# Sort stage of a graph network kernel: placing half without a loop, roots on ScalarE and VectorE

## The edit

In placing, every engine's blocks are written out instead of looped, with block numbers as constants. VectorE's two ranks of a tile stand directly ahead of its two selections, where all eight ranks of a block stood ahead of all selections; offset and statistics of the nodes come between the one-hots and these pairs. The rank's keys and the sent rows are read from `payload` directly, without the copies `key_now` and `cargo`. In both halves the root is a Sqrt on ScalarE and a reciprocal on VectorE; normalisation comes two blocks after the load instead of one, the stores three instead of two; in counting the offset follows the one-hots.

```diff
+def all_blocks(blocks, body, unroll):
+    for b in range(blocks):
+        body(b, b % unroll, b // unroll)
...
-            run_blocks(sp, EDGE_BLOCKS, placing, 4)
-            finish_nodes(store_x, 2)
+            all_blocks(EDGE_BLOCKS, placing, 4)
+            finish_nodes(store_x, 3)
...
             def find_offset(m, q, t):
-                dve.wait_ge(rstd_done, m + 1)
+                dve.wait_ge(root_done, m + 1)
                 if later(m, 4):
                     dve.wait_ge(xn_done, m - 3)
+                dve.reciprocal(rstd[:, q, :], root[:, q, :]).then_inc(rstd_done, 1)
+                dve.wait_ge(rstd_done, m + 1)
                 dve.scalar_tensor_tensor(offset[:, q, :], mv[:, q, :, 0], -1.0, rstd[:, q, :], ALU.mult, ALU.mult).then_inc(offset_done, 1)
...
             def counting(b, s, turn):
+                two_slots(count)(b, s, turn)
                 beside(find_offset, 1, False)(b, s, turn)
-                two_slots(count)(b, s, turn)
                 beside(statistics, 0, False)(b, s, turn)
...
-                dve.tensor_copy(key_now[w][:, s, :], k.payload[w][:, bass.ds(b * TB, TB), 0]).then_inc(keys_staged[w], 1)
...
             def place_block(b, s4, turn4):
                 s, turn = s4 % 2, turn4 * 2 + s4 // 2
-                beside(find_offset, 1, True)(b, s4, turn4)
                 for w in BOTH:
                     prepare(w, b, s, turn)
+                beside(find_offset, 1, True)(b, s4, turn4)
+                beside(statistics, 0, True)(b, s4, turn4)
                 for w in BOTH:
-                    rank_block(w, b, s, turn)
-                    if later(b, 1):
-                        dve.wait_ge(found_ok[w], b * TB)
-                beside(statistics, 0, True)(b, s4, turn4)
+                    dve.wait_ge(rows_in[w][s], turn * 16 + 16)
+                    if later(b):
+                        dve.wait_ge(place_ready[w], b - 1)
                 for j in range(TB):
                     for w in BOTH:
+                        if later(b, 1):
+                            dve.wait_ge(ranked[w], b * TB + j - 3)
+                        dve.scalar_tensor_tensor(junk2[:, w, j, :], key_row[w][:, s, j * P:(j + 1) * P], k.payload[w][:, b * TB + j, 0:1], k.before[:, :],
+                                                 ALU.is_equal, ALU.mult, accum_out=rank[w][:, s, j:j + 1]).then_inc(ranked[w], 1)
+                    for w in BOTH:
                         dve.wait_ge(looked[w], b * TB + (j + 1))
...
-                    dve.tensor_copy(cargo[w][:, s, :, :], k.payload[w][:, bass.ds(b * TB, TB), :]).then_inc(cargo_ready[w], 1)
-            run_blocks(dve, EDGE_BLOCKS, place_block, 4)
+            all_blocks(EDGE_BLOCKS, place_block, 4)
...
-            run_blocks(pe, EDGE_BLOCKS, place_block)
+            all_blocks(EDGE_BLOCKS, place_block, 2)
...
+            def find_root(m, q, t):
+                act.wait_ge(aggr_done, m * TB + TB)
+                if later(m, 4):
+                    act.wait_ge(rstd_done, m - 3)
+                act.activation(root[:, q, :], mv[:, q, :, 1], ACT.Sqrt, bias=k.eps[:, 0:1]).then_inc(root_done, 1)
...
-                    beside(normalise(j), 1, True)(b, s, turn)
-                beside(keep_nv, 0, True)(b, s, turn)
-            run_blocks(act, EDGE_BLOCKS, keep, 4)
+                    if j == 1:
+                        beside(find_root, 0, True)(b, s, turn)
+                        beside(keep_nv, 0, True)(b, s, turn)
+                    beside(normalise(j), 2, True)(b, s, turn)
+            all_blocks(EDGE_BLOCKS, keep, 4)
...
-            def rstd_of(m, q, t):
...
-                pool.tensor_tensor(rstd[:, q, :], shifted[:, q, :], k.neg_half[:, :], ALU.pow).then_inc(rstd_done, 1)
-            run_blocks(pool, EDGE_BLOCKS, beside(rstd_of, 0, False), 4)
...
-                                                in_=cargo[w][:, s, j, :], in_offset=None).then_inc(sent[w][s], 16)
-            run_blocks(pool, EDGE_BLOCKS, placing, 4)
+                                                in_=k.payload[w][:, b * TB + j, :], in_offset=None).then_inc(sent[w][s], 16)
+            all_blocks(EDGE_BLOCKS, send, 2)
```

More of the change, by code:

```diff
@@ L288, in sort_edges @@
         found, rank, place = pair("found", [P, 2, TB]), pair("rank", [P, 2, TB]), pair("place", [P, 2, TB], I32)
-        cargo, key_now = pair("cargo", [P, 2, TB, 4]), pair("key_now", [P, 2, TB])
         xv, tail = sb("xv", [P, 4, TB * XA]), sb("tail", [P, TB * XA])
@@ L292, in sort_edges @@
         stats, mv = sb("stats", [P, 4, TB, 6]), sb("mv", [P, 4, TB, 2])
-        shifted, rstd, offset = (sb(n, [P, 4, TB]) for n in ("shifted", "rstd", "offset"))
+        root, rstd, offset = (sb(n, [P, 4, TB]) for n in ("root", "rstd", "offset"))
         total = [ps(f"total{w}", [P, 512]) for w in BOTH]
@@ L304, in sort_edges @@
         rows_in = [[sem(f"rows_in{w}{s}") for s in range(2)] for w in BOTH]
-        keys_staged, ranked, cargo_ready = two("keys_staged"), two("ranked"), two("cargo_ready")
+        ranked, place_ready = two("ranked"), two("place_ready")
         sent = [[sem(f"sent{w}{s}") for s in range(2)] for w in BOTH]
@@ L308, in sort_edges @@
         x_in, stored = ([sem(f"{n}{q}") for q in range(4)] for n in ("x_in", "stored"))
-        stats_done, aggr_done, shift_done, rstd_done, offset_done, xn_done = (
-            sem(n) for n in ("stats_done", "aggr_done", "shift_done", "rstd_done", "offset_done", "xn_done"))
+        stats_done, aggr_done, root_done, rstd_done, offset_done, xn_done = (
+            sem(n) for n in ("stats_done", "aggr_done", "root_done", "rstd_done", "offset_done", "xn_done"))
         block = nc.Block()
@@ L367, in counting @@
                 beside(load_x, 0, False)(b, s, turn)
-                beside(store_x, 2, False)(b, s, turn)
+                beside(store_x, 3, False)(b, s, turn)
             def placing(b, s, turn):
@@ L372, in placing @@
                 beside(load_x, 0, True)(b, s, turn)
-                beside(store_x, 2, True)(b, s, turn)
+                beside(store_x, 3, True)(b, s, turn)
             run_blocks(sp, EDGE_BLOCKS, counting, 4)
-            run_blocks(sp, EDGE_BLOCKS, placing, 4)
-            finish_nodes(store_x, 2)
+            all_blocks(EDGE_BLOCKS, placing, 4)
+            finish_nodes(store_x, 3)
             for q in range(4):
@@ L400, in statistics @@
                 if later(m, 4):
-                    dve.wait_ge(xn_done, m - 3)
+                    dve.wait_ge(root_done, m - 3)
+                    dve.wait_ge(offset_done, m - 3)
                 dve.wait_ge(stats_done, m * TB + TB)
@@ L455, in prepare @@
                 make_onehots(dve, w, b, s, onehots2[w])
-                dve.tensor_copy(key_now[w][:, s, :], k.payload[w][:, bass.ds(b * TB, TB), 0]).then_inc(keys_staged[w], 1)
-            def rank_block(w, b, s, turn):
-                dve.wait_ge(keys_staged[w], b + 1)
-                dve.wait_ge(rows_in[w][s], turn * 16 + 16)
-                if later(b, 1):
[L463 to L467, removed]
             def place_block(b, s4, turn4):
                 s, turn = s4 % 2, turn4 * 2 + s4 // 2
-                beside(find_offset, 1, True)(b, s4, turn4)
                 for w in BOTH:
                     prepare(w, b, s, turn)
+                beside(find_offset, 1, True)(b, s4, turn4)
+                beside(statistics, 0, True)(b, s4, turn4)
                 for w in BOTH:
-                    rank_block(w, b, s, turn)
-                    if later(b, 1):
-                        dve.wait_ge(found_ok[w], b * TB)
-                beside(statistics, 0, True)(b, s4, turn4)
+                    dve.wait_ge(rows_in[w][s], turn * 16 + 16)
+                    if later(b):
+                        dve.wait_ge(place_ready[w], b - 1)
                 for j in range(TB):
                     for w in BOTH:
+                        if later(b, 1):
[3 more added lines that the diff above has]
+                    for w in BOTH:
                         dve.wait_ge(looked[w], b * TB + (j + 1))
+                        if later(b, 1):
+                            dve.wait_ge(found_ok[w], b * TB + j - 3)
                         dve.scalar_tensor_tensor(junk[:, w, j, :], look[w][:, j % 2, 0:NCOL], 1.0, oh_col[w][:, s, j, :],
@@ L489, in place_block @@
                     dve.wait_ge(ranked[w], b * TB + TB)
-                    dve.scalar_tensor_tensor(place[w][:, s, :], found[w][:, s, :], 1.0, rank[w][:, s, :], ALU.add, ALU.add).then_inc(cargo_ready[w], 1)
-                    dve.tensor_copy(cargo[w][:, s, :, :], k.payload[w][:, bass.ds(b * TB, TB), :]).then_inc(cargo_ready[w], 1)
-            run_blocks(dve, EDGE_BLOCKS, place_block, 4)
+                    dve.scalar_tensor_tensor(place[w][:, s, :], found[w][:, s, :], 1.0, rank[w][:, s, :], ALU.add, ALU.add).then_inc(place_ready[w], 1)
+            all_blocks(EDGE_BLOCKS, place_block, 4)
             finish_nodes(find_offset, 1)
@@ L556, in counting @@
                 for j in range(TB):
```

(22 more changed lines are left out.)

## The computation

```python
def _layernorm(x, axis=-1, eps=1e-05):
    m = jnp.mean(x, axis=axis, keepdims=True)
    v = jnp.var(x, axis=axis, keepdims=True)
    return (x - m) / jnp.sqrt(v + eps)
...
    edge_index = jnp.stack([src, dst])
    x = _layernorm(x + _L0_gnn_ref(x, edge_index, node_vec, ...), axis=-1)   # sums over edges by src
    x = _layernorm(x + _L1_gnn_ref(x, edge_index, edge_weight1, ...), axis=-1)  # sums over edges by dst
    x = _layernorm(x + _L2_gnn_ref(x, edge_index, ...), axis=-1)
    x = _layernorm(x + _L3_gnn_ref(x, ..., src, dst), axis=-1)
    return x
```

## The kernel as it stood

| | |
|---|---|
| median of 3 runs | 6804.9 us |
| profiled execution | 6806.7 us, span 6803.8 us |
| VectorE busy | 4579.1 us, 67% of the span |
| GpSimd busy | 4330.3 us, 64% |
| TensorE busy | 4433.1 us, 65% |
| ScalarE busy | 2862.1 us, 42% |
| first issue to last issue of the sends (GpSimd, L597) | 362.5 to 1042.9 us |

### Profiler output for the unedited kernel

One profiled execution on the slowest core, in us unless ns is written; L12 is line 12 of the kernel. 1 busy time (PEld: TensorE's weight loads), 2 busy tenths in 40 slices (PEclk: granted clock), 3 DMA queues, 4 the chain that ended last, 5 costly groups with the idle time before them and its releaser, 6 DMA issues. The chain is left out here.

```text
span 6803.8 us, 93827 instructions
## 1 busy us (share of the span) xinstructions
PE 4433.1 (65%) x17989; PEld 2613.9 (38%) x17989; DVE 4579.1 (67%) x13390; ACT 2862.1 (42%) x5929; POOL 4330.3 (64%) x4820
## 2 busy tenths in 40 slices
PE   4576663444388788855788878888866656655530
PEld 1133332333255455533455543333334444433320
DVE  6788885777644466689688868888853335556668
ACT  2244442444344334467333336666642223322237
POOL 1166665777677777733677755555557777777766
PEclk7588886777699999999899989999988778889975
DMA  3333334444377699899333322222246678889989
GB/s 116 130 99 95 92 96 131 137 137 137 102 208 209 191 283 279 251 354 373 109 85 85 85 65 81 82 81 82 83 143 207 203 241 278 280 272 321 324 289 340
DMA packets 900526, 1217.67 MB, mean 179 GB/s; under 512 B 125383, under 2 KB 532122, under 8 KB 900294
## 3 DMA queue, kind: packets, MB, share of 16 engines
q1 hardware_dynamic: 774130, 968.42, 45.1%
q0 software_dynamic: 122304, 245.49, 12.0%
q10 hardware_dynamic: 3910, 1.98, 0.1%
HBM read 789.45 MB, written 426.51 MB: 179 GB/s over the span
## 5 line engine op out<-in xcount | busy, mean ns | idle before, releaser
L1040 POOL DMA_INDIRECT pair<-sage_y,at_pair x588 | 581.1, 988 | 204.9 <-issue 168.4
L597 POOL DMA_INDIRECT sorted<-sort_cargo,sort_place x392 | 388.8, 992 | 218.6 <-issue 114.4
L1032 POOL DMA_INDIRECT sage_rows<-pair,at_other x392 | 394.3, 1006 | 131.7 <-issue 117.6
L1132 PE MATMUL sage_p_m<-sage_ut,all_w 128*128 128x512 f32 x588 | 370.5, 716 | 152.3 <-DVE sage_ot L1243 149.1
L1040 POOL DMA_INDIRECT pair<-conv_y,at_pair x392 | 380.1, 970 | 138.6 <-issue 113.7
L1161 ACT ACTIVATE sage_ut<-sage_p_t 128x512 f32<-128x512 f32 x294 | 175.9, 598 | 602.4 <-PE sage_p_t L1118 587.4
L1939 PE MATMUL ffn_p_f<-ffn_hidden,Wf 128*128 128x512 f32 x784 | 413.7, 619 | 0.0
L1930 PE MATMUL ffn_p_h<-ffn_xt,Wf 128*128 128x512 f32 x784 | 388.9, 598 | 2.4 <-ACT ffn_xt L1957 2.4
L530 PE MATMUL sort_look<-sort_base,sort_oh_turned 128*128 128x391 f32 x784 | 358.2, 586 | 9.6 <-DVE sort_junk L483 9.6
L1243 DVE TENSOR_SCALAR sage_ot<-sage_p_m,vec 128x512 f32<-128x512 f32 x196 | 146.1, 745 | 318.1 <-PE sage_p_m L1132 317.8
L1964 ACT ACTIVATE ffn_hidden<-ffn_p_h,vec 128x512 f32<-128x512 f32 x392 | 268.0, 684 | 214.9 <-PE ffn_p_h L1930 214.9
(11 more groups left out here) (318 smaller groups left out, 14569.3 us busy)
## 6 DMA issues: line engine op xcount, KB each, us to landing
sage_a<-pair SPq DMA_DIRECT2D x196, 512.0 KB
pair<-sage_yo SPq DMA_DIRECT2D x294, 256.0 KB, 4.0
pair<-layer_zeros SPq DMA_DIRECT2D x98, 512.0 KB
pair<-conv_yo SPq DMA_DIRECT2D x196, 256.0 KB, 3.9
conv_a<-pair SPq DMA_DIRECT2D x98, 512.0 KB
value_a<-pair SPq DMA_DIRECT2D x98, 512.0 KB
last_a<-pair SPq DMA_DIRECT2D x98, 512.0 KB
sage_same<-same SPq DMA_DIRECT2D x147, 256.0 KB
```

Of the source, the lines that this page charges most:

```text
L597: pool.indirect_dma_start(out=k.sorted_dram[w][:, :], out_offset=bass.IndirectOffsetOnAxis(ap=place[w][:, s, j:j + 1], axis=0), in_=cargo[ ...
L1032: pool.indirect_dma_start(out=rows[:, b % 4, j * W:(j + 1) * W], out_offset=None, in_=source[0:NPAD, :], in_offset=bass.IndirectOffsetOnAx ...
L1040: pool.indirect_dma_start(out=halves, out_offset=bass.IndirectOffsetOnAxis(ap=k.at_pair[:, t:t + 1], axis=0), in_=y[:, b % 4, j * D:(j + 1 ...
L1132: pe.matmul(p_m[0][:, :], k.W[f"fc{node[1]}1"] if gated else node[1], ut[:, q % 4, :], start=True, stop=True).then_inc(m0_done, 1)
```

## Measured

Faster: a run takes 2.3% less time than it did.

The kernel takes 6654.1 us, median of 4 runs (6651.7 to 6655.4), beside 6807.3 us before (4 runs): ratio 0.9774, 95% interval 0.9762 to 0.9786, 153 us less. The profiled execution took 6654.6 us, with a span of 6652.6 us.

What follows compares the result with a forecast made beforehand. VectorE, working in order, was taken to set placing's pace. Placing's 32 + 46 + 43 - 8 = 113 us plus counting's 55 us gave 168 us, 6804.9 to about 6637 us, range 6570 to 6715 us.

Steps and rivals of the forecast that it cites:

- Its premise: In the sort stage's placing, VectorE, working in order, sets the pace at 14.0 us a block; GpSimd's sends, 10.2 us, have slack.
- Counting: First half of the sort stage: the loop stays, the offset no longer waits for GpSimd's power; 55 us less.
- the offset's wait of 70.1 us for GpSimd's power: In counting: should vanish with the offset behind the one-hots and the root on ScalarE, less 8 us of reciprocals.
- loads would wait for a younger store: In counting: the store coming one block later makes loads wait for it and may return a few us.
- the reserve for it: In counting: a few us held back for loads waiting on a younger store, within the 55 us counted.
- Placing: Second half of the sort stage: 113 us less, from 14.0 to about 11.7 us a block.
- The loop's turn: In placing: VectorE's issue wait at the loop body's first instruction, 4.35 us each, goes; 43 us less.
- The selections' wait for TensorE's lookups: In placing: 46.2 us of VectorE waiting, most expected to be filled by the interleaved ranks; counted as 46 us less.
- The two copies: In placing: the copies from payload, 15.4 and 16.4 us, leave VectorE's path; 32 us less.
- The reciprocals: On VectorE: 49 times 167 ns come in, 8 us more in placing; counting's saving is likewise cut by 8 us.
- The way to slower: In placing: code without a loop waits 4.35 us for instructions in each of 49 blocks, 213 us more, near 6850; slower 0.04.
- the rest of the program keeps its time: Outside the first stage, the sorting and the layer norm beside it, the change alters no time.

## Looking back

### Why the prediction was right

The forecast was 6637 us, 168 us less than before; measured were 6654 us, 153 less. Its premise holds: in the sort stage VectorE, working in order, set the pace, and what the change gains are VectorE's own waits and its two copies. In placing its idle time fell from 113.3 to 28.3 us. Two parts, each undone alone, weigh about the same. One is in counting: VectorE now makes its one-hots before it asks for the root of the node block. With the power back on GpSimd (6636.9 us), putting the offset ahead of the one-hots again, and nothing else, cost 69.7 us, and the first block was placed at 361.1 us, as before the change. The other is the loop in placing: with both copies back (6665.7 us), putting the loops back as well cost 74.5 us.

That the two halves together come to 168.3 us, almost exactly the forecast 168, is partly luck: counting gave 8 us more than forecast and placing 8 us less.

- Counting, forecast 55 us less, measured 63.2. That the offset's wait of 70.1 us for GpSimd's power would go was right. Two reasons were given, the offset behind the one-hots and the root on ScalarE; the first alone was enough: with the power put back on GpSimd in both halves, but asked for behind the one-hots, the wait stayed away and the kernel took 6636.9 us, 17 us less than with ScalarE's root and VectorE's 98 reciprocals, 10.6 us of it up to the last placed block. Whether ScalarE's root would have been enough with the offset still ahead, no run shows. That loads would wait for a younger store was right too (84.3 us of SyncE's time), but VectorE's wait for loads stayed at 5.1 us, so the reserve for it was not needed.
- Placing, forecast 113 us less, measured 105.1. The loop's turn was priced at 43 us; writing out the old kernel's placing alone, without another change, shortened it by 39.6 us, and putting the loops back made VectorE wait 43.9 us in 11 turns. The selections' wait for TensorE's lookups was priced at 46 us; it went from 46.2 to 10.1 us. That not all of it goes is part of the miss. Taking away the loop alone first raises it to 61.4 us, so loop and order do not simply add, and their shares depend on which is undone first (the loops put back into the new order cost 72.2 us, the old order put back into code without loops 25.0 us). The later normalisation and stores, and the new place of the node work in placing, were not undone alone there.
- The two copies were the term priced too high: 32 us, from their busy time. Put back, they lengthened placing by 21.0 us: 13.4 us of busy time, 0.07 us a copy, and 7.6 us of idle time. A copy's row of 0.16 us overlaps the next instruction's, which starts 0.07 to 0.09 us after it; that distance is what the copy itself takes from the engine.
- The reciprocals were priced at 8 us in each half; with GpSimd's power in their place placing was 6.3 us and counting 4.3 us shorter.
- The way to slower, instruction waits in each block of written-out code, did not come: VectorE shows 0.8 us of issue waits in all of placing after the change, none over 0.3 us, and 43.9 us in 11 turns when the loops are put back. The Trainium skill, Runtime: NRT & Kernel Launch, section Instruction fetch mechanics, says that instructions are fetched ahead in sequence, and that a taken branch to a target outside the small buffered window waits for a fetch. The trace agrees with both halves of that by these numbers, though it does not show the fetch itself. VectorE's shorter loop in counting, which stays, waited only 3.3 us in 10 turns.

What did not hold is "the rest of the program keeps its time". The stage gave 168.3 us up to its last placed block, and 15 us of that are missing at the end. The stretch behind the last send took 5760.9 us before and 5778.2 us after, a few us each in several stages (first layer, feed-forward, last pass). In the six experiments, whose code there is the same, it lies between 5764.7 and 5776.3 us. Over the eight traces the first layer takes 758.3 to 763.7 us from its first gather to its last send, the feed-forward 922.7 to 927.5 us from its first to its last hidden activation, the last pass 214.6 to 219.8 us from its first to its last normalisation; the changed kernel has the highest figure in each, and no part that was undone moves them in step. That the code of the sort shifts these stages was not tested, and one profile of each kernel does not tell it from their own scatter (the four runs of the kernel before spread over 13 us); this stays open.

### What to carry to other kernels

On an engine that works in order and sets the pace, look first at where it asks for another engine's answer: one call moved behind 3 us of its own work was worth 69.7 us, about as much as taking out a loop, and behind that work the faster engine for the answer was worth nothing. Price a loop by its own idle time at the first instruction of its body times its turns (4.35 us a turn in placing, 0.33 in counting), and expect more on top where instructions carry computed block numbers; but undo and redo in both orders before a gain is split among parts, since the wait for the lookups rose from 45.6 to 61.4 us when the loop alone went. Price short instructions by the distance between their starts, not by their busy time.

### What the runs showed of the hardware

- A turn of VectorE's loop of four blocks in placing left it idle for 4.38 us (43.9 us in 11 turns); TensorE waited 5.95 us behind it for the next one-hot. Written out, the same instructions ran without it. The turns of its shorter loop in counting, about 26 instead of 63 instructions a block, took 3.3 us in 10.
- Copies of 128x16 on VectorE: 0.17 us in their rows; the next instruction started 0.09 us after one, and one started 0.08 us after the instruction ahead.
- Sqrt on ScalarE beside its copies and Identity activations needed one table load of 1283 ns at that line in the whole stage, not one a block:

```profile
L541 ACT ACT_TABLE_LOAD x1 | 1.3, 1283 | 45.9 <-DMA sort_xv<-in_x 45.9
L560 ACT ACT_TABLE_LOAD x1 | 1.3, 1283 | 0.0
```
